# A graph-attention and expert kernel: projections transposed in fp32 and split afterwards, normalisation and its roots regrouped

### What does this kernel compute?

```python
def _layernorm(x):  # (x - mean) / sqrt(var + 1e-5), over 128 features
...
# x: (3327, 128) fp32, adj: (3327, 3327) int32
f = _layernorm(x)
Qn = _cos_normalize(f @ Wq.T)          # each row divided by its norm
Kn = _cos_normalize(f @ Wk.T)
att = softmax(where(adj > 0, Kn @ Qn.T, NEG), axis=1)
x = x + 0.5 * (att @ f) + 0.5 * f
x = x + mixture_of_experts(_layernorm(x))   # 64 experts, the best 2 of each token
```

### What does the change do?

The divided rows `qn` are transposed as fp32 (four 128x128 transposes a pair, in place of eight fp16 ones). ACT and DVE then take the high and low parts from PSUM and write them to `qk` themselves; the buffer `hl` and the copy `copy_qk` are gone, and the stages after the division come one round earlier. ACT normalises both tiles of a pair, where DVE did the even one. POOL takes the roots for two pairs in one call, and most of its constants are made ahead of the first roots.

```diff
-        qtp = [a.bitcast(fp16).rearrange("p (u q n) -> p u q n", u=2, q=4) for a in (accf[1], route[:, :])]
+        qtp = [a.rearrange("p (u w n) -> p u w n", u=2, w=2) for a in (accf[1], route[:, :])]
...
+        def qk_part(m, part):
+            return qk_parts[:, :, part, 256 * m:256 * m + 256].rearrange("p w (u n) -> p u w n", u=2)
...
-        def setup_rounds(stages, start=-4, stop=PAIRS + 2):
+        def setup_rounds(stages, start=-4, stop=PAIRS + 1):
... (POOL; its definition moves behind seven constants)
             def row_scale(m):
+                if m % 2 == 0 and m < PAIRS - 1:
+                    return
+                t0, t1 = 4 * (m // 2), 2 * m + 2
                 pool.wait_ge(stats_s, m + 1)
-                link(pool.tensor_scalar(varep[:, two], moments[:, two, 1], EPS, None, ALU.add))
-                pool.tensor_tensor(rstd[:, two], varep[:, two], m_half[:, 0:2], ALU.pow).then_inc(rstd_s, 1)
+                link(pool.tensor_scalar(varep[:, t0:t1], moments[:, t0:t1, 1], EPS, None, ALU.add))
+                pool.tensor_tensor(rstd[:, t0:t1], varep[:, t0:t1], m_half[:, 0:t1 - t0], ALU.pow).then_inc(rstd_s, 1)
... (PE)
-                pe.wait_ge(hl_s, m + 1)
+                pe.wait_ge(qn_s, m + 1)
                 for u in range(2):
-                    for q in range(4):
-                        last = nc.tensor.transpose(qtp[m % 2][:, u, q, :], hl[:, m % 2, 2 * u + q // 2, q % 2, :],
-                                                   id16[:, :])
+                    for w in range(2):
+                        last = nc.tensor.transpose(qtp[m % 2][:, u, w, :], qn[:, m % 2, 2 * u + w, :], id32[:, :])
...
-            setup_rounds(((-1, transpose_f), (2, first_scores), (2, transpose_qk), (-1, project)))
+            setup_rounds(((-1, transpose_f), (1, first_scores), (1, transpose_qk), (-1, project)))
... (ACT)
             def qk_high(m):
-                act.wait_ge(qn_s, m + 1)
-                if m >= 2:
-                    act.wait_ge(qt_s, m - 1)
-                A(hl[:, m % 2, :, 0, :], qn[:, m % 2, :, :], ACT.Copy).then_inc(hi_s, 1)
+                act.wait_ge(qt_s, m + 1)
+                A(qk_part(m, 0), qtp[m % 2], ACT.Copy).then_inc(hi_s, 1)
...
-            def copy_qk(m):
-                act.wait_ge(qt_s, m + 1)
-                A(qk[:, :, 256 * m:256 * m + 256].rearrange("p q (u n) -> p u q n", u=2), qtp[m % 2], ACT.Copy)\
-                    .then_inc(qtc_s, 1)
...
-            def normalise_odd(m):
+            def normalise(m):
                 act.wait_ge(shift_s, m + 1)
-                A(f32_sb[:, 2 * m + 1, :], x_sb[:, 2 * m + 1, :], ACT.Identity, scale=rstd[:, 2 * m + 1:2 * m + 2],
-                  bias=shift[:, m:m + 1]).then_inc(fodd_s, 1)
+                for t in (2 * m, 2 * m + 1):
+                    last = A(f32_sb[:, t, :], x_sb[:, t, :], ACT.Identity, scale=rstd[:, t:t + 1],
+                             bias=shift[:, t:t + 1])
+                last.then_inc(f_s, 1)
...
-            setup_rounds(((-1, normalise_odd), (0, squares), (1, qk_high), (-1, copy_ft), (-1, f_high),
-                          (2, first_exps), (2, copy_qk)))
+            setup_rounds(((-1, normalise), (0, squares), (-1, copy_ft), (1, first_exps), (1, qk_high),
+                          (-1, f_high)))
... (DVE)
             def row_shift(m):
-                dve.wait_ge(rstd_s, m + 1)
-                t = 2 * m + 1
-                V.scalar_tensor_tensor(shift[:, m:m + 1], moments[:, t, 0:1], -1.0, rstd[:, t:t + 1],
+                dve.wait_ge(rstd_s, m // 2 + 1)
+                two = slice(2 * m, 2 * m + 2)
+                V.scalar_tensor_tensor(shift[:, two], moments[:, two, 0], -1.0, rstd[:, two],
                                        ALU.mult, ALU.mult).then_inc(shift_s, 1)
-
-            def normalise_even(m):
...
             def qk_low(m):
                 dve.wait_ge(hi_s, m + 1)
-                V.tensor_tensor(hl[:, m % 2, :, 1, :], qn[:, m % 2, :, :], hl[:, m % 2, :, 0, :], ALU.subtract)\
-                 .then_inc(hl_s, 1)
+                V.tensor_tensor(qk_part(m, 1), qtp[m % 2], qk_part(m, 0), ALU.subtract).then_inc(qtc_s, 1)
...
-            setup_rounds(((-2, row_shift), (-1, normalise_even), (0, sum_squares), (-4, row_moments), (1, qk_low),
-                          (0, normalise_qk), (1, first_mask)))
+            setup_rounds(((-2, row_shift), (0, sum_squares), (-4, row_moments), (1, qk_low), (0, normalise_qk),
+                          (1, first_mask)))
```

More of the change, by code:

```diff
@@ L80, in gnn_moe_program @@
         qn = s1[:, 12 * P:20 * P].rearrange("p (s g h) -> p s g h", s=2, g=4)
-        hl = s1[:, 20 * P:28 * P].bitcast(fp16).rearrange("p (s g l n) -> p s g l n", s=2, g=4, l=2)
+        qk_parts = qk.rearrange("p (w l) n -> p w l n", l=2)
         y_sb = [w1_sb[:, c * NPAD:(c + 1) * NPAD].rearrange("p (t d) -> p t d", d=D) for c in range(2)]
-        wqk = s1[:, 28 * P:30 * P]
-        at = [30 * P]
+        wqk = s1[:, 20 * P:22 * P]
+        at = [22 * P]
         def setup_store(*shape):
@@ L101, in gnn_moe_program @@
         rstd = setup_store(TILES)
-        shift = setup_store(PAIRS)
+        shift = setup_store(TILES)
         ss = setup_store(PAIRS, 4)
@@ L217, in gnn_moe_program @@
         shift_s = sem("shifts_made")
-        f_s = sem("f_of_even_tiles_made")
-        fodd_s = sem("f_of_odd_tiles_made")
+        f_s = sem("f_made")
         fhi_s = sem("f_high_made")
@@ L228, in gnn_moe_program @@
         rn_s = sem("row_norms_made")
-        hl_s = sem("qk_split")
         qt_s = sem("qk_transposed")
-        qtc_s = sem("qk_transposed_copied")
+        qtc_s = sem("qk_split")
         mask_s = sem("mask_made")
@@ L437, in _ @@
                                     base=0, pattern=[[1, P]], channel_multiplier=-1))
-            def row_scale(m):
-                pool.wait_ge(stats_s, m + 1)
-                two = slice(2 * m, 2 * m + 2)
-                link(pool.tensor_scalar(varep[:, two], moments[:, two, 1], EPS, None, ALU.add))
-                pool.tensor_tensor(rstd[:, two], varep[:, two], m_half[:, 0:2], ALU.pow).then_inc(rstd_s, 1)
-            setup_rounds(((-4, row_scale),), stop=-2)
             link(pool.memset(csum[:, :], 0.0))
@@ L455, in _, with row_scale @@
                            allow_small_or_imprecise_dtypes=True))
+            def row_scale(m):
+                if m % 2 == 0 and m < PAIRS - 1:
+                    return
+                t0, t1 = 4 * (m // 2), 2 * m + 2
+                pool.wait_ge(stats_s, m + 1)
+                link(pool.tensor_scalar(varep[:, t0:t1], moments[:, t0:t1, 1], EPS, None, ALU.add))
+                pool.tensor_tensor(rstd[:, t0:t1], varep[:, t0:t1], m_half[:, 0:t1 - t0], ALU.pow).then_inc(rstd_s, 1)
+            setup_rounds(((-4, row_scale),), stop=-2)
             link(pool.iota(srow[:, :], [[0, 1]], base=0, channel_multiplier=1,
@@ L577, in transpose_f @@
                 pe.wait_ge(f_s, m + 1)
-                pe.wait_ge(fodd_s, m + 1)
                 if m >= 2:
@@ L838, in f_high @@
                 act.wait_ge(f_s, m + 1)
-                act.wait_ge(fodd_s, m + 1)
                 A(fx[:, 2 * m:2 * m + 2, D:2 * D], f32_sb[:, 2 * m:2 * m + 2, :], ACT.Copy).then_inc(fhi_s, 1)
-            def copy_qk(m):
-                act.wait_ge(qt_s, m + 1)
-                A(qk[:, :, 256 * m:256 * m + 256].rearrange("p q (u n) -> p u q n", u=2), qtp[m % 2], ACT.Copy)\
-                    .then_inc(qtc_s, 1)
             act.wait_ge(id_s, 1)
             A(eg[:, :], id32[:, 0:2], ACT.Exp)
-            def normalise_odd(m):
+            def normalise(m):
                 act.wait_ge(shift_s, m + 1)
-                A(f32_sb[:, 2 * m + 1, :], x_sb[:, 2 * m + 1, :], ACT.Identity, scale=rstd[:, 2 * m + 1:2 * m + 2],
-                  bias=shift[:, m:m + 1]).then_inc(fodd_s, 1)
+                for t in (2 * m, 2 * m + 1):
+                    last = A(f32_sb[:, t, :], x_sb[:, t, :], ACT.Identity, scale=rstd[:, t:t + 1],
+                             bias=shift[:, t:t + 1])
+                last.then_inc(f_s, 1)
             def exps(b, odd, k):
@@ L992, in normalise_qk @@
                 if m >= 2:
-                    dve.wait_ge(hl_s, m - 1)
+                    dve.wait_ge(qt_s, m - 1)
                 V.tensor_tensor(qn[:, m % 2, :, :], qkp[m % 2].rearrange("p (g h) -> p g h", g=4),
```

### What does the profiler show before the change?

How to read it: one execution, slowest core, us unless ns; L and a number is a source line. 1 busy time by engine, 2 the same in 40 slices (tenths; PEclk the granted TensorE clock), 3 DMA queues, 4 the chain that set the end, 5 groups by cost and what they waited for, 6 DMA issues and landing times.

```text
span 528.2 us, 16859 instructions
## 1 busy us (share of the span) xinstructions
PE 477.3 (90%) x5319; PEld 432.0 (82%) x5320; DVE 395.5 (75%) x1050; ACT 338.8 (64%) x802; POOL 286.7 (54%) x345
## 2 busy tenths in 40 slices
PE   6766799999999999999999999888999999999980
PEld 4544699999999999999999999767888887988850
DVE  3796668899999999999999997764555555555527
ACT  3797776666667666666666766206777667777730
POOL 6896103364372552734627337243777777777750
PEclk9998899999999999999999999999999999999995
DMA  8990576855837549436265348413333333322118
GB/s 340 221 167 2 223 269 217 314 165 207 297 141 270 199 170 332 154 146 235 74 243 165 123 171 368 142 31 87 93 88 88 85 94 85 84 51 53 40 39 348
DMA packets 38867, 87.43 MB, mean 166 GB/s; under 512 B 6623, under 2 KB 30016, under 8 KB 34100
## 3 DMA queue, kind: packets, MB, share of 16 engines
q1 hardware_dynamic: 32980, 79.89, 46.6%
q0 software_dynamic: 5344, 6.91, 4.1%
q10 hardware_dynamic: 512, 0.23, 0.2%
HBM read 74.14 MB, written 16.96 MB: 172 GB/s over the span
## 4 chain that ended last, share of the span: by engine, by line
PE 65%; DVE 15%; issue 9%; POOL 6%; DMA 3%; ACT 1%; DVEq 0%; POOLq 0%; SPq 0%; ACTq 0%
PE score L631 16%; PE acc L649 6%; PE acc L653 6%; PE acc L651 5%; PE acc L746 5%; PE score L628 5%; PE score L758 5%; PE route L758 5%; PE spare L746 3%; PE score L738 3%; DVE plo L1020 3%; DVE big L959 2%; PE score L746 2%; POOL w_sb L468 2%; DVE w_sb L994 1%
## 5 line engine op out<-in xcount | busy, mean ns | idle before, releaser
L631 PE MATMUL score<-big 128*128 (+1 forms) x1014 | 158.7, 274 | 0.0
L864 ACT ACTIVATE p<-score 128x512 f32<-128x512 f32 x169 | 101.0, 598 | 73.2 <-PE score L631 54.5
L551 POOL DMA_INDIRECT yt<-big x115 | 112.2, 976 | 43.5 <-ACT big L913 23.6
L1020 DVE TENSOR_TENSOR plo<-p,phi 128x512 f16<-128x512 f32 x169 | 120.4, 719 | 16.3 <-ACT phi L865 13.7
L649 PE MATMUL acc<-fx,phi 128*128 128x129 f16 x676 | 124.4, 219 | 1.6 <-DVE plo L1020 1.6
L653 PE MATMUL acc<-fx,plo 128*128 128x129 f16 x676 | 124.8, 222 | 0.0
L651 PE MATMUL acc<-fx,phi 128*128 128x128 f16 x676 | 124.2, 219 | 0.0
L865 ACT ACTIVATE phi<-score 128x512 f16<-128x512 f32 x169 | 100.5, 594 | 0.0
L628 PE MATMUL score<-idm,big 128*128 128x128 bf16 x676 | 93.3, 220 | 0.0
L631 PEld LDWEIGHTS score<-big 128*128 128x128 f16 x1014 | 85.6, 98 | 4.0
L517 POOL DMA_INDIRECT xs<-pay,posi x52 | 66.7, 1282 | 25.8 <-DVE posi L1112 13.7
(11 more groups left out here) (155 smaller groups left out, 847.2 us busy)
## 6 DMA issues: line engine op xcount, KB each, us to landing
big<-adj_in SPq DMA_DIRECT2D x26, 1664.0 KB, 7.5
w_sb<-w_in SPq DMA_DIRECT2D x8, 1032.0 KB, 10.0
big<-xs SPq DMA_DIRECT2D x115, 65.0 KB, 1.8
xs<-padrow SPq DMA_DIRECT2D x1, 4160.0 KB, 31.0
big<-w_in SPq DMA_DIRECT2D x1, 3328.0 KB
w_sb<-yt SPq DMA_DIRECT2D x4, 512.0 KB, 5.0
yt<-big POOLq DMA_INDIRECT x115, 2.2
big<-w_in SPq DMA_DIRECT2D x1, 1664.0 KB
```

The source lines that it names most:

```text
L551: pool.indirect_dma_start(out=yt[:, :], out_offset=bass.IndirectOffsetOnAxis(ap=xg[:, c, D:D + 1].bitcast(i32), axis=0), in_=ys[:, c, :], ...
L631: last = mm(o, qk[:, a, cols], qk[:, c, ds(b * 256, 256)], start=False, stop=(n == 2 and j == 1), skip_group_check=True)
L864: A(p32[:, r, :], score[r][:, :], ACT.Exp)
L1020: V.tensor_tensor(plo[:, r, :], p32[:, r, :], phi[:, r, :], ALU.subtract).then_inc(lo_s, 1)
```

### How long did it take before?

| what | value |
|---|---|
| profiled execution | 530.14 us, span 528.2 us |
| PE busy | 477.3 us (90%) |
| DVE, ACT, POOL busy | 395.5, 338.8, 286.7 us |
| busy in 20 to 40 us: PE, DVE, ACT, POOL | 13.71, 18.25, 19.17, 18.15 us |
| DVE's division of the projections by their norms (L994) starts, pairs 1, 3, 4, 5, 6, 7, 8 | 17.81, 24.65, 27.74, 30.86, 33.95, 37.08, 40.17 us |
| the same, pairs 9, 10, 11, 12 | 43.66, 47.12, 51.44, 55.50 us |
| POOL in the round from 35.69 us: L467, L468, L443, L444, L473 | 0.24, 1.04, 0.23, 0.80, 0.66 us |
| ACT in the same round: L854, L822, L828, L834, L840, L844 | 0.49, 0.60, 0.64, 0.38, 0.41, 1.02 us |
| PE: two fp32 transposes (L582), then eight fp16 ones (L606), at 31.93 us | 0.44 us, 0.61 us |
| granted PE clock in 10 us stretches from 30, 40, 50, 60, 70 us | 1.00, 0.93, 0.84, 0.89, 1.00 |
| first step of accumulation (L649) on PE | 62.53 us |

### What did the forecast say?

The change was taken to act only on setup, with POOL nearly full in the middle rounds and attention at PE's pace, so early gains reach the end: 0.1 + 1.9 + 0.75 + 1.5 = 4.2 us, hence 526.2 us, range 523.8 to 529.2.

### Faster or slower?

About level: a run takes 0.44% less time than it did.

| | before | after |
|---|---|---|
| median of 20 runs | 532.16 us (529.24 to 533.78) | 529.23 us (527.32 to 530.86) |
| ratio to before, 95% interval | | 0.9956 (0.9941 to 0.9971) |
| profiled execution, span | 530.14 us, 528.2 us | 528.46 us, 526.6 us |
| division of pair 3 starts | 24.65 us | 23.08 us |
| of pair 8 | 40.17 us | 40.79 us |

The change makes the kernel faster by 0.44%, 2.3 us by the ratio (its interval is 1.5 to 3.1 us; the two medians differ by 2.9), where 4.2 us were forecast. Setup gains 1.57 us up to pair 3, loses 2.19 us from there to pair 8, where it is 0.62 us behind the kernel before, and gains again after it.

The account below looks back on a forecast made before the run.

Parts of the forecast that it names:

- the start: Setup up to the third pair's roots: constants ahead of the first roots, no ACT copy before the fourth pair's squares; gain 1.9 us.
- the late rounds: Setup, pairs 9 to 11: no roots beside them, each gains the even tile's normalisation of 0.26 us; 0.75 us in all.
- the end of setup: After the last division: transposes need the division alone, scores don't wait for mask or low part; gain 1.5 us.
- the middle: Setup, pairs 4 to 8: rounds with paired roots 3.3 us, without 2.85, mean about 3.08; gain 0.1 us.
- The serial loop through ACT: Setup rounds, transpose through ACT to division: put at 2.9 us; at 3.6, nine rounds lose 4.5 us, about 531.5 us.

### Why was the prediction right in direction and wrong in size?

It forecast 4.2 us from four terms, hence 526.2 us and a range of 523.8 to 529.2; the median came out at 529.23 us, just above it, and the time fell by 2.3 us, a ratio of 0.9956 (0.9941 to 0.9971). Up to the first step of accumulation 3.08 us were gained, and they divide as follows.

| stretch | forecast | measured |
|---|---|---|
| start, to pair 3's division | 1.9 us | 1.57 us |
| pair 3 to pair 8 | 0.1 us | -2.19 us |
| pair 8 to pair 12 | 0.75 us | 2.16 us |
| from there to the first accumulation | 1.5 us | 1.54 us |

The kernel became faster because the start, the late rounds and the end of setup gained 5.27 us together; the middle took 2.19 us of it back. Two terms missed by much, one 2.3 us too high and one 1.4 us too low. That the total came nearer than they did is luck.

**The step that failed is the middle: "they alternate, 3.3 and 2.85, and the mean stays about 3.08".** Rounds came out at 4.03 and 2.82 us, and three of the five up to pair 8 were long ones. The forecast added up POOL's work in a round with roots and left out who waits for it. DVE's shift (minus the mean times the reciprocal root of the variance, which ACT's normalisation needs) of an even pair stands at the head of DVE's round, and its roots are now made together with those of the pair behind, that is at the end of POOL's round just before. DVE works in order, so its sum of squares, which doesn't need these roots, waits as well: 0.65 us of idle time, and then 0.46 us more because the shift takes 0.61 instead of 0.15 us beside POOL's `f_low`, the subtraction that makes the low part of f. This is the main cause of the shortfall, and it is shown from two sides. With the roots made one pair at a time and all else kept, the rounds fell to 2.95 us and the kernel took 525.35 us, a ratio of 0.9877 (0.9834 to 0.9920) to the kernel before. With the roots still paired but made one round earlier, the rounds were 3.29 and 2.82 us, which is what the forecast had, and the ratio 0.9900 (0.9866 to 0.9934).

**Late rounds, forecast 0.75 us, measured 2.16 us.** The even tile's normalisation, 0.26 us in three rounds, did go. Unforeseen was POOL's small scale of four columns (the instruction ahead of the norm's root, L467 before and L473 after): in the four last rounds it had taken 0.60 us beside DVE's low part of the projections, a subtraction with both inputs in SBUF, and it now takes 0.23 us, 0.37 us less a round. In two of these rounds the subtraction, with one input now in PSUM, still runs beside the scale and doesn't hold it; in the two others it comes behind the scale. With the transposes and the split alone the scale fell to 0.23 us as well, there because the subtraction always came behind it, and pair 8 to pair 12 gained only 1.00 us. The Trainium skill's page "SBUF — State Buffer", section "Who interferes with whom", has the rule: DVE's second SBUF input comes through a read interface shared with GpSimd. The trace agrees in both directions: here POOL was held (0.60 us), at the shift DVE was (0.61 us).

**Start, forecast 1.9 us, measured 1.57 us.** With the constants put back behind the first roots, pair 3's division came at 24.27 us against 23.08: 1.2 us of it are theirs, by one trace each. With single roots it came at 22.46 us, so the wait for paired roots had already cost 0.62 us here; without it the start would have given more than forecast.

**End of setup, forecast 1.5 us, measured 1.54 us.** That the transposes need the division alone holds in every trace. The match of the size leans on the clock: both traces had a stretch at 1.2 GHz among the first scores. In three other traces of kernels with these transposes it was at 2.4 GHz throughout, and the same stretch took 4.44 us instead of 5.49. For the kernel before there is no such trace, so how much of the 1.54 us is left at full clock isn't shown, and the match may be luck.

**The serial loop through ACT**, the forecast's way to a slower kernel at 531.5 us, did not bind: with two normalisations on ACT and single roots the rounds were 2.95 us, all POOL's. A shorter loop through ACT can bind, though: division, shift, two normalisations, squares, sum, root. With the shift moved behind the division ACT lost its lead and the kernel took 540.64 us, a ratio of 1.0179 (1.0145 to 1.0214), at 4.32 to 4.54 us in nearly every round.

**The whole change against its part.** With only the fp32 transposes and the split behind them the kernel took 529.85 us, a ratio of 0.9967 (0.9945 to 0.9990), and the intervals of this ratio and of the whole change's (0.9941 to 0.9971) overlap. Its last division starts at 54.96 us, 1.0 us later than with the whole change, 53.96 us; the first accumulation, at 59.40 against 59.45 us, hides this only because the clock was higher. So the regrouped normalisation and roots, with the constants, are worth 1.0 us up to the last division: they brought a better start and better late rounds and, as placed, gave most of it back in the middle.

**What stays open** is the way from the first accumulation to the end. The 3.1 us were whole at the end of attention (334.22 against 337.33 us), but the spans differ by 1.6 us. From the last matmul of attention to the end it was 190.9 us before and 192.4 us after. The busy times and the granted PE clock (the number behind POOL's), 340 to 350 us, first the kernel before and then the kernel after:

```profile
340.00:350.00 10.00, 7.86 (x75) 6.44 (x73) 6.21 (x31) 0.59 (x2) 4.73 (x8) 1.00 0.10 28
340.00:350.00 10.00, 8.34 (x64) 6.48 (x65) 6.68 (x36) 0.59 (x2) 3.81 (x5) 0.83 0.07 22
```

All seven traces of this case divide by this. Where the clock was at 1.00 from 330 to 370 us, the last part took 190.9 us (before), 191.1 us (the transposes and the split alone) and 191.3 us (the shift behind the division). Where it fell for some us it took 192.4 us (after), 193.6 us (single roots), 194.4 us (constants behind the first roots) and 194.8 us (roots a round earlier). The durations bear the column out: the matmuls of 0.27 us in these 10 us took up to 0.42 us after the change and none over 0.28 before. A mean of 0.83 over 10 us is 1.7 us of full pace lost, about the 1.5 us that are missing; this is an estimate from the rows above. An earlier end of attention alone doesn't bring the fall: with the transposes and the split alone attention ended at 334.2 us too, and the clock stayed at 1.00. Why the clock fell in some of these single executions and not in others was not tried.

The absolute time stood on a low base as well: the kernel before had a median of 530.39 us in its first three runs and 532.16 us in twenty.

### What carries over to other kernels?

When work is batched, ask for each consumer when the item that it needs becomes ready, and what stands behind that wait on an engine that works in order: the sum of the producer's busy time doesn't show it. Give a batch as much more lead as it is long; one more round of lead made paired roots harmless here, though no faster than single ones. A wait that is moved rather than removed can take another engine's lead away, so follow it through every engine of the ring before you move it.

### What did the runs show that was not expected?

- A tiny DVE instruction (two columns) took 0.61 instead of 0.15 us beside a POOL subtraction, and a tiny POOL instruction 0.60 instead of 0.24 us beside a DVE subtraction. With one DVE input in PSUM, POOL's took 0.23 us. Not every POOL instruction is held: a root of four columns took its usual 1.04 us, from 36.01 us in the kernel before, with DVE's subtraction of two SBUF inputs beside it from 36.19 us.
- Four fp32 transposes of 128x128 took 0.66 us, about as much as eight in fp16, 0.61 us, both at 2.4 GHz.
- The granted-clock column of the kernel before reads 1.00 from 8 to 20 us, yet its two transposes (L582) took 0.69 us at 11.74 us and 0.44 us at 25.71 us. Here the durations tell the pace and the column doesn't. The two rows of PE's timeline before:

```profile
11.74 0.69 PE L582 MATMUL score<-id,w_sb 128*128 128x128 f32 x2 [0.62 <-DVE w_sb L983]
...
25.71 0.44 PE L582 MATMUL score<-id,w_sb 128*128 128x128 f32 x2 [1.20 <-DVE w_sb L983]
```
